# GNN layer and top-k expert feed-forward on one core: second payload sides of the 480-column sort units moved to GpSimd, and the order at the join, the exponentials and the joint points changed

## The edit

For the units of the two streams whose stage has at most 512 comparisons in a part (`given`: 480 columns, 14 units of a turn) GpSimd makes the whole second payload side, VectorE's second predicated copy and ScalarE's payload copy are left out, and the seed that reuses the bank waits for the first side instead of the second. The third run's payloads are kept by GpSimd instead of ScalarE. At the join the next turn's first keys are compared ahead of the join's payloads. At a joint point the second payload side of two units earlier is written before the larger keys instead of after them. The exponentials and the weighting take places without other work of ScalarE.

```diff
+        self.given = [u < streams and self.shared[u] and comparisons(STAGES[s]) // parts <= BANK
+                      for u, (s, _, parts) in enumerate(units)]
+        kinds = {"units": [True] * self.n, "seconds": [not given for given in self.given],
+                 "copies": [s not in (0, FLIP) and not given for s, given in zip(stages, self.given)], "minima": [s != FLIP for s in stages],
...
-    eighths = 3 if u >= turn.streams else 6 if turn is REGULAR and u in turn.free else 4
+    eighths = 8 if turn.given[u] else 3 if u >= turn.streams else 6 if turn is REGULAR and u in turn.free else 4
...
-        WEIGH = EXPS + 2
-        INVERT = EXPS + NT + 2
+        INVERT = EXPS + NT + 3
         SCALE = INVERT + 1
-        BEGIN = SCALE + NT
+        BEGIN = SCALE + NT - 1
...
-            todo = beside(turn, ahead, lag, 1, BEGIN)
+            todo = beside(turn, ahead, lag, 0, BEGIN)
...
+        gates_taken = {spot - 1 for spot in asking}
+        exps_at = [u for u in range(EXPS, INVERT) if u not in gates_taken][0:NT]
+        weigh_at = [u + 2 for u in exps_at]
...
@@ GpSimd
+            def keep_pays(turn, i, u):
+
+                pool.wait_ge(pays_done, turn.done("seconds", i, u))
+                pool.wait_ge(pays_taken, turn.done("sums", i, u))
+                settle(pool, pool_waits)
+                pays = pay[:, :].rearrange("p (i b t) -> p i b t", b=BLK, t=NT)[:, :, 2, :]
+                for half in range(2):
+                    pool.tensor_copy(third_pays[half], pays[:, half * 128:half * 128 + 128, :]).then_inc(kept_pays, 1)
...
+                    if turn.units[u] == (JOIN, 0, 2):
+                        keep_pays(turn, i, u)
@@ ScalarE
-                    act.wait_ge(pays_done, turn.done("units", i, 0) + (u - NMASK + 1))
+                    read = u - NMASK + 1
+                    act.wait_ge(pays_done, turn.done("seconds", i, max(read, 0)) + min(read, 0))
+                    if read > 0 and turn.given[read - 1]:
+                        act.wait_ge(moved, turn.done("moves", i, read))
...
-                if s in (0, FLIP):
+                if s in (0, FLIP) or turn.given[u]:
                     return
...
-                    elif following is not None:
-                        seed(following, i + 1, 0)
...
                         if turn is REGULAR:
-                            act.wait_ge(pays_done, turn.done("units", i, 0))
-                        for q in range(1, NSET):
-                            preset(q)
+                            act.wait_ge(pays_done, turn.done("seconds", i, 0))
+                        preset(1)
+                    if turn is not CLOSING and u == 1:
+                        preset(2)
                     if turn.units[u] == (JOIN, 0, 2):
                         keep_keys()
+                        seed(following, i + 1, 0)
...
-                    if turn is REGULAR and EXPS <= u < EXPS + NT:
-                        if u == EXPS:
+                    if turn is REGULAR and u in exps_at:
+                        if u == exps_at[0]:
...
-                    if turn.units[u] == (JOIN, 1, 2):
-                        keep_pays()
@@ VectorE
-                    dve.wait_ge(pay_copied, turn.done("moves", i, u + 1))
+                    if not turn.given[u]:
+                        dve.wait_ge(pay_copied, turn.done("copies", i, u + 1))
...
-                elif s != FLIP:
+                elif s != FLIP and not turn.given[u]:
                     was = pay_was(turn, u)
...
+                    if u in turn.joint:
+                        second_pays(turn, i, u - 2)
                     larger_keys(turn, i, u)
-                    if u > 1:
+                    if u > 1 and u not in turn.joint:
                         second_pays(turn, i, u - 2)
...
                     larger_keys(turn, i, u)
                     smaller_keys(turn, i, u)
+                    if turn.units[u] == (JOIN, 1, 2):
+                        larger_keys(following, i + 1, 0)
+                        smaller_keys(following, i + 1, 0)
                     first_pays(turn, i, u - 1)
                     second_pays(turn, i, u - 1)
-                if following is not None:
-                    larger_keys(following, i + 1, 0)
-                    smaller_keys(following, i + 1, 0)
```

More of the change, by code:

```diff
@@ L135, in __init__ @@
         self.shared = [s not in (0, JOIN, FLIP) for s in stages]
-        kinds = {"units": [True] * self.n, "minima": [s != FLIP for s in stages],
+        self.given = [u < streams and self.shared[u] and comparisons(STAGES[s]) // parts <= BANK
+                      for u, (s, _, parts) in enumerate(units)]
+        kinds = {"units": [True] * self.n, "seconds": [not given for given in self.given],
+                 "copies": [s not in (0, FLIP) and not given for s, given in zip(stages, self.given)], "minima": [s != FLIP for s in stages],
                  "moves": [s not in (0, FLIP) for s in stages], "sums": self.shared}
@@ L992, in experts @@
         PIECES = 2 * NHALF
-        NSET, NKEPT = 3, 3
+        NSET, NKEPT = 3, 2
         AHEAD = NT - 1
@@ L1064, in experts @@
                                                     sem("mask_made"))
-        kept, bias_set, bias_ready, slots_primed = sem("kept"), sem("bias_set"), sem("bias_ready"), sem("slots_primed")
+        bias_set, bias_ready, slots_primed = sem("bias_set"), sem("bias_ready"), sem("slots_primed")
+        kept_keys, kept_pays = sem("kept_keys"), sem("kept_pays")
         pay_copied, moved, pays_done, pay_set = sem("pay_copied"), sem("moved"), sem("pays_done"), sem("pay_set")
         pays_added, pays_taken = sem("pays_added"), sem("pays_taken")
-        sort_waits = sem("sort_waits")
+        sort_waits, pool_waits = sem("sort_waits"), sem("pool_waits")
         max_ready, exp_ready, inv_ready = sem("max_ready"), sem("exp_ready"), sem("inv_ready")
@@ L1220, in experts @@
         asking = beside_all(REGULAR, asked_early, asked_late, 2)
-        REGULAR.free = {u for u in range(REGULAR.n) if not WEIGH <= u < WEIGH + NT
+        gates_taken = {spot - 1 for spot in asking}
+        exps_at = [u for u in range(EXPS, INVERT) if u not in gates_taken][0:NT]
+        weigh_at = [u + 2 for u in exps_at]
+        assert exps_at[NT - 1] < INVERT and weigh_at[0] < SCALE
+        REGULAR.free = {u for u in range(REGULAR.n) if u not in weigh_at
                         and all(work is nothing for work, _ in asking.get(u, []))}
@@ L1452, in add_pays @@
             def add_pays(turn, i, u):
-                pool.wait_ge(pays_done, turn.done("units", i, turn.needs[u]))
+                pool.wait_ge(pays_done, turn.done("seconds", i, turn.needs[u]))
                 pool.wait_ge(pays_taken, turn.done("sums", i, turn.needs[u]))
@@ L1473, in features_sorted @@
             def features_sorted(turn, i, u):
-                pool.wait_ge(pays_done, turn.done("units", i, u))
+                pool.wait_ge(pays_done, turn.done("seconds", i, u))
                 pool.wait_ge(pays_taken, turn.done("sums", i, u))
@@ L1486, in sort @@
                         add_pays(turn, i, u)
-                    if turn is REGULAR and WEIGH <= u < WEIGH + NT:
-                        if u == WEIGH:
+                    if turn is REGULAR and u in weigh_at:
+                        if u == weigh_at[0]:
                             features_sorted(turn, i, SORTED + 1)
-                        weigh(i - 1, u - WEIGH)
+                        weigh(i - 1, weigh_at.index(u))
                     for work, args in todo.get(u, []):
                         work(*args)
+                    if turn.units[u] == (JOIN, 0, 2):
+                        keep_pays(turn, i, u)
                 if turn.shared[turn.n - 1]:
@@ L1618, in keep_keys @@
             def keep_keys():
[L1619 to L1624, removed]
+                act.copy(third_key, key[:, :].rearrange("p (i b t) -> p i b t", b=BLK, t=NT)[:, :, 2, :]).then_inc(kept_keys, 1)
             def preset(q):
@@ L1646, in copy_pays @@
                 s, part, _ = turn.units[u]
-                if s in (0, FLIP):
+                if s in (0, FLIP) or turn.given[u]:
                     return
-                act.wait_ge(pays_done, turn.done("units", i, turn.needs[u]))
+                act.wait_ge(pays_done, turn.done("seconds", i, turn.needs[u]))
                 act.wait_ge(pays_taken, turn.done("sums", i, turn.needs[u]))
@@ L1676, in sort @@
                         seed(turn, i, u + 1)
-                    elif following is not None:
-                        seed(following, i + 1, 0)
                     if turn is not CLOSING and u == 0:
                         if turn is REGULAR:
-                            act.wait_ge(kept, i * NKEPT)
+                            act.wait_ge(kept_pays, i * NKEPT)
                         preset(0)
                         if turn is REGULAR:
-                            act.wait_ge(pays_done, turn.done("units", i, 0))
-                        for q in range(1, NSET):
```

(18 more changed lines are left out.)

## What the kernel has to compute

```python
pe = softmax(posembed @ pos_w + pos_b, axis=-1)
y = _moe_mlp(h, sg_w, su_w, sd_w)                      # h = layernorm(x), 625 x 768
for i in range(16):
    gate_feature = h * pe[i] @ gate_w + gate_b         # 625 x 768
    gate_weight, gate_idx = top_k(gate_feature, 384)   # sorted
    gate_weight = softmax(gate_weight, axis=-1)
    gathered = take_along_axis(h, gate_idx, axis=-1)
    y = y + _moe_mlp(gathered * gate_weight, eg_w[i], eu_w[i], ed_w[i])
# layernorm of y, silu(. @ m1_w + m1_b) @ m2_w + m2_b, added to x
```

## The kernel as it stood

| | before |
|---|---|
| median of 3 runs | 6527.94 us (6523.31 to 6537.23) |
| profiled execution | 6528.06 us, span 6526.2 us |
| PE busy | 5668.0 us (87%) |
| DVE busy | 5168.4 us (79%) |
| POOL busy | 4136.3 us (63%) |
| ACT busy | 2656.1 us (41%) |

### One profiled run, no edit

How to read it: one execution, slowest core, us unless ns; L and a number is a source line. 1 busy time by engine, 2 the same in 40 slices (tenths; PEclk the granted TensorE clock), 3 DMA queues, 4 the chain that set the end, 5 groups by cost and what they waited for, 6 DMA issues and landing times. The chain is left out here.

```text
span 6526.2 us, 70284 instructions
## 1 busy us (share of the span) xinstructions
PE 5668.0 (87%) x16428; PEld 2994.9 (46%) x16428; DVE 5168.4 (79%) x6614; ACT 2656.1 (41%) x4418; POOL 4136.3 (63%) x3675
## 2 busy tenths in 40 slices
PE   8989999889888888888888888888888888889988
PEld 4545554445444444444444444444444444445555
DVE  4011012999999999999999999999999999998841
ACT  0000001445454545454545454555555544544431
POOL 0543034668777777777777777777777776767740
PEclk9999999989999999999999999999999999999999
DMA  3365245000000000000000000000000000001101
GB/s 124 111 158 158 105 143 154 1 22 15 15 15 16 15 16 15 30 1 30 1 30 1 30 14 17 15 16 15 16 16 15 16 15 16 15 30 37 37 25 43
DMA packets 113770, 254.57 MB, mean 39 GB/s; under 512 B 36105, under 2 KB 46863, under 8 KB 113323
## 3 DMA queue, kind: packets, MB, share of 16 engines
q1 hardware_dynamic: 70442, 180.18, 7.9%
q0 software_dynamic: 42880, 69.46, 4.3%
HBM read 214.75 MB, written 34.58 MB: 38 GB/s over the span
## 5 line engine op out<-in xcount | busy, mean ns | idle before, releaser
L1370 PE MATMUL mask_ps<-key,neg_ident 125*125 125x480 f32 (+7 forms) x4128 | 1877.5, 573 | 583.2 <-DVE key L1757 576.9
L1465 POOL TENSOR_TENSOR pay<-pay_side,pay 125x480 int32<-125x480 int32 (+9 forms) x1120 | 1306.7, 1167 | 641.4 <-DVE pay L1780 633.2
L1643 ACT COPY mask_ps<-key 125x960 f32<-125x960 f32 (+7 forms) x1152 | 954.7, 829 | 1706.1 <-DVE pay L1797 1029.0
L1457 POOL TENSOR_TENSOR pay_side<-pay 125x480 int32<-125x480 int32 (+9 forms) x1120 | 1301.2, 1162 | 338.3 <-DVE pay L1797 160.9
L1370 PEld LDWEIGHTS mask_ps<-key,neg_ident 125*125 125x125 f32 x4128 | 729.1, 191 | 1473.6 <-DVE key L1757 1012.8
L1780 DVE COPY_PREDICATED pay<-mask_ps,pay 125x960 f32<-125x960 int32 (+6 forms) x1120 | 1240.4, 1108 | 58.5 <-POOL pay_side L1457 24.0
L1747 DVE TENSOR_TENSOR key<-mask_ps,key 125x960 f32<-125x960 f32 (+6 forms) x1120 | 1091.9, 975 | 61.7 <-PE mask_ps L1370 37.6
L1757 DVE TENSOR_TENSOR key<-mask_ps,key 125x960 f32<-125x960 f32 (+6 forms) x1120 | 1092.7, 976 | 0.0
L1370 PE MATMUL mask_ps<-key_top,neg_ident 125*125 125x480 f32 (+3 forms) x1472 | 607.1, 541 | 139.8 <-DVE key_top L1757 129.3
L1317 PE MATMUL slot_ps<-w_exp,hid 128*125 128x384 f32 x1920 | 672.4, 488 | 8.8 <-issue 8.8
L1289 PE MATMUL slot_ps<-u_feat,w_exp 128*128 128x312 f32 (+1 forms) x2304 | 666.2, 426 | 0.4 <-ACT u_feat L1533 0.4
(11 more groups left out here) (189 smaller groups left out, 5435.9 us busy)
## 6 DMA issues: line engine op xcount, KB each, us to landing
w_rel_g<-L_gnn_W SPq DMA_DIRECT2D x16, 2304.0 KB, 23.4
w_exp<-L_ffn_ed_w SPq DMA_DIRECT2D x16, 2304.0 KB, 8.4
messages_dram<-rows_g SPq DMA_DIRECT2D x12, 1875.0 KB
w_exp<-L_ffn_eg_w SPq DMA_DIRECT2D x16, 1152.0 KB, 5.5
w_exp<-L_ffn_eu_w SPq DMA_DIRECT2D x16, 1152.0 KB, 7.9
messages_dram<-rows_g SPq DMA_DIRECT2D x20, 375.0 KB
root_w_g<-L_gnn_root SPq DMA_DIRECT2D x2, 2304.0 KB
w_exp<-L_ffn_sg_w SPq DMA_DIRECT2D x4, 1152.0 KB, 5.7
```

The costliest lines, as they stand in the source:

```text
L1370: last = pe.matmul(mask, neg_ident[0:TP, 0:TP], operand, start=False, stop=True, skip_group_check=True)
L1457: pool.tensor_tensor(shares(pay_was(turn, u), turn, u)[1].bitcast(I32), first, second, ALU.add).then_inc(pays_added, 1)
L1465: pool.tensor_tensor(second, shares(pay_was(turn, u), turn, u)[1].bitcast(I32), first, ALU.subtract).then_inc(pays_taken, 1)
L1643: act.copy(seed_of(turn, u), compared(turn, u)[0]).then_inc(seeded, 1)
```

## On the chip

The kernel needs nearly the same time, 0.15% less.

The changed kernel takes 6519.17 us (median of 20 runs, 6511.31 to 6528.57), the kernel before in the same comparison 6528.7 us (20 runs, 6519.4 to 6541.65). The ratio is 0.9985, 95% interval 0.9979 to 0.9991: some 10 us or 0.15% faster, where 6423 us had been forecast (range 6370 to 6495 us).

The account below looks back on a forecast made before the run. VectorE was taken to bound the sort's turns. From the kernel before (6528.7 us measured), 84 us for copies, about 20 for masks, 22 at the join and 10 for seeds, 136 together, less 31 given back, made 6423 us (range 6370 to 6495).

Parts of the forecast that it names:

- gain of 136 us before GpSimd's losses: Whole kernel: 84 us from copies, about 20 us at joint points, 22 us at the join, 10 us for seeds.
- VectorE sets the pace: Turns of the sort: VectorE, busy 772 of 800 us against TensorE's 677 and GpSimd's 593, bounds the span.
- The 14 copies are worth 84 us: Second payload sides: 14 fewer VectorE copies save 5.2 us a turn, 84 us over 15 regular turns and the opening.
- The new order is worth 52 us: VectorE's waits: about 20 us saved for masks at joint points, 22 us at the join, 10 us for seeds.
- GpSimd gives back 31 us: Sort turns: GpSimd's other work and masks from TensorE make VectorE wait in places, 2 us a turn, 31 us.
- The strongest way to end slower: GpSimd's sum and difference 1.5 us late at 14 units: 21 us a turn, some 6700 us; slower by over 0.2%: 0.08.

## Review

### Why the prediction was wrong

The main cause: the forecast counted on a gain of 136 us before GpSimd's losses, and the change brought 49 us; 39 us of that it lost to GpSimd, almost all at one pair of units, where GpSimd's longer sums meet the weighting of the tokens. With the 14 copies left out and nothing given to GpSimd the kernel took 6476.3 us (0.9925 of the time before), with the whole change 6519.2 us (0.9985), and with only that one pair of units shared as before 6484.7 us (0.9923). The forecast had 31 us given back. That was near; the gain was almost three times too large.

**VectorE sets the pace** in the turns of the sort. Right. It is busy 774 of 800 us in the regular turns after the change and 772 before. That TensorE might set the pace instead is answered by the kernel with the copies left out and nothing given: its turn of 314.0 us is 2.1 us shorter than that of the same kernel with the copies, with TensorE's work as it was.

**The 14 copies are worth 84 us.** These are the predicated copies of the second payload side that VectorE no longer makes in a turn. This step failed most. It priced each copy at its recorded duration, 0.44 us for 240 columns and 0.30 us for 120, 5.2 us a turn. Compared with the new order alone, leaving the copies out made a turn 2.1 us shorter and the kernel 0.30% or about 20 us faster.

Two things lie between. Durations of neighbours on VectorE overlap: from the start of the copy to that of the next instruction are 0.32 and 0.19 us, so the seven copies of each kind take 3.5 us a turn. And the copy stood between the larger keys and the smaller keys, which wait on the semaphore of the larger ones. With nothing between them they start 0.93 us apart at 720 columns, where the copy had started after 0.81 us; 0.12 us at 14 places is 1.7 us a turn. That leaves 1.9 us (before rounding), which is near the 2.1 us measured; single turns of the kernel with the new order alone lie between 314.2 and 318.2 us, so the means of 12 turns do not allow a closer comparison. ScalarE's copies of the same units were left out in the same run and were not tested apart. The same gap of 0.12 us appeared when the copies were kept and only made after the smaller keys.

The Trainium skill, page "VectorE: DVE Perf Modes", section "The DRAIN you can't avoid", says that a next VectorE operation that is not held back starts before the pipeline of the one before is empty, and that in its measurement a semaphore after each of eight chained copies cost nothing extra. On the first the trace agrees: a copy starts 0.81 us after a key operation that is recorded with 0.92 us. On the second it differs: the wait on the neighbour costs 0.12 us here.

**The new order is worth 52 us.** This is the order at the join, at the joint points and of the exponentials: 20 us of waits for masks at the joint points, 22 us at the join and 10 us for seeds. Measured alone it is 0.45% or 29 us, and in its trace 8.7 us of that lie in the opening turn and the first half of the first regular one. The waits that it was aimed at did go: at the join from 21.8 to 0 us, for seeds from 21.8 to 5.6 us, for masks ahead of the keys from 28.8 to 14.0 us (all in about 14 turns), together as much as forecast. But others grew: with the new order alone VectorE's recorded waits fell from 9.2 to 6.6 us a turn, some 37 us in 14 turns, and the turn from 317.4 to 316.1 us. Two further things were missed. Starting the other products one unit earlier moved the places at which GpSimd may take three quarters instead of half of the second side, largely onto units whose halves lie in two banks and can only be cut in the middle. VectorE got back longer copies, 2 of 480 columns for 240 and 2 of 360 for 180 in each turn; with the old places the changed kernel is 0.22% or 14 us faster (6508.0 us). The prediction has no term for this. And at two joint points a copy now stands right behind the first side that it waits for, so that a second wait on a neighbour appears; what that costs was not run by itself.

**GpSimd gives back 31 us.** Measured 39 us (0.9925 to 0.9985). The size was near, the picture was not: the loss had been spread over the turn as 2 us here and there. GpSimd was 66% busy over the whole span and 77% in the regular turns, and at 12 of the 14 units its longer work cost nothing beyond the intervals of the ratios (0.9923 with the pair exempt, 0.9925 with nothing given). At the first pair behind the part in which the units of two experts alternate it has a sum of 1.20 us, a weighting of 1.19 us, a difference of 1.20 us and the next sum of 0.95 us to do in one go, and VectorE waits 1.06 us for the last. With this pair exempt that wait is gone, and the turn is 2.9 us shorter (316.9 to 314.0 us). The direct wait is 1.1 us of that. A further 1.1 us are waits for TensorE's masks (4.3 to 3.2 us), and 0.3 us for ScalarE; what is left the trace does not show as waits.

**The strongest way to end slower** was GpSimd late by 1.5 us at each of the 14 units. It was late by 1.1 us, and mainly at one place in a turn. With the old order, in which the five weightings fall on consecutive units, it was late at two, and there GpSimd's second sides by themselves made the kernel 0.69% slower (6567.8 us). So the rival was the right one to fear, though it put the lateness at every one of the 14 units, and the two parts of the change are not independent.

Still open is how much of the 2.9 us is due to the clock alone (below), as no run held the clock fixed.

### What to carry to other kernels

Price an instruction on the pacing engine by the start-to-start times around it, not by its duration, and ask what it was filling: an independent instruction between two dependent ones is partly free, and taking it out returns less than its row shows. Before work is moved to an engine that is 74% busy, look at what that engine does in the same few microseconds at each place; here two of fourteen places decided whether GpSimd's part gained or lost (0.9923 of the time before without them, 0.9985 with them, 0.9955 with nothing moved). When a schedule shifts by one slot, recompute every set that is derived from it and see what lands on units that can't use it.

### What the runs showed of the hardware

Turns of one and the same kernel differ with TensorE's granted clock. In the changed kernel with GpSimd's three-quarter shares at their old places, six of the 12 turns take 317.2 to 317.7 us and the last four 313.6 to 314.1 us. The instructions are the same; a long turn has two waits that the short one does not have, where a first side waits 0.71 and 2.70 us for a mask. At the second of them, TensorE first in the long turn and then in the short one:

```profile
3589.87 2.69 PE L1377 MATMUL mask_ps<-key,neg_ident 125*125 125x480 f32 x4 [2.01 <-DVE key L1771]
3592.49 1.64 PE L1310 MATMUL slot_ps<-gate_b,ones 1*125 1x384 f32 x2
3594.06 3.95 PE L1312 MATMUL slot_ps<-gate_w,xs 128*125 128x384 f32 x6
...
5168.97 1.88 PE L1377 MATMUL mask_ps<-key,neg_ident 125*125 125x480 f32 x4 [2.01 <-DVE key L1771]
5170.77 0.91 PE L1310 MATMUL slot_ps<-gate_b,ones 1*125 1x384 f32 x2
5171.61 2.20 PE L1312 MATMUL slot_ps<-gate_w,xs 128*125 128x384 f32 x6
```

The same six products take 3.95 us in one turn and 2.20 us in the other. The last columns of the stretches around them (granted clock, DMA share, GB/s) go with it:

```profile
3590.00:3600.00 10.00, 10.00 (x18) 4.37 (x19) 7.30 (x9) 2.79 (x5) 6.55 (x6) 0.66 0.45 179
...
5170.00:5180.00 10.00, 9.34 (x26) 4.31 (x25) 10.00 (x12) 4.68 (x7) 8.28 (x6) 1.00 0.37 147
```

The granted clock was 0.66 on average in the one (part of it at 1.2 GHz) and 1.00 in the other (2.4 GHz), although TensorE had been idle for the same 2.01 us just before in both. TensorE is full for these 10 us, the mask waits behind the gate products, and VectorE loses 2.7 us. Over the 12 turns the time at half clock mostly goes with the length of the turn: 178 and 181 us in the two fastest kernels, 222 us in the changed one, 277 and 334 us in the two slowest. The kernel of these rows is an exception, with 238 us and a mean turn of 315.9 us. Which of the two causes the other is not settled by these runs. The Trainium skill, page "TensorE: Matmul & The Clock Gate", section "HAM oscillation — how this bites in real kernels", describes a kernel whose waits for data from DMA throw TensorE back to the slow clock again and again. Here too the clock falls again and again, two to five times in each of the 12 turns, with VectorE as what TensorE waits for; but the same wait of 2.01 us stood before a fall and before none.
